# A fused block of attention and a quantized feed-forward part: last result stored in two column halves, first q stack made in halves, down units given buffers of their own, last tile shared out over more engines

## What was changed

The store of the last tile's result is split into two column halves, computed by two VectorE operations and sent on the queues of SyncE and ScalarE. In the last tile, VectorE does one `h_back` and one `h_low` that GpSimd did. The q stack of chunk 0 is copied in two halves of the heads, the first on a semaphore of its own, and the maximum scores of chunk 0 go by heads first; they wait for the second half at step 8. The normalisation of chunk 1 moves from ScalarE to VectorE, behind the first gate maxima, whose weights now come in a load of their own. `v_product(0)` moves ahead of chunk 1's transposes, GpSimd does two `q_low` before the statistics of chunk 1, and ScalarE issues the up weights and scales Wo the second time after the first `q_out` of chunk 1. Chunk 0 now does 8 instead of 16 q products ahead of its scores. Three units of w_down get transposed into spare columns, and their slots are loaded again at once.

```diff
@@ -90,7 +90,10 @@
         ql = sb("ql", [P, KT, CH], f16, ph)
-        am = sb("w_maxima", [P, 2 * FT * XB + KT * FB], f32, ph)
+        PAD = 1024 - 2 * FT * XB
+        am_all = sb("w_maxima", [P, PAD + 2 * FT * XB + KT * FB], f32, ph)
+        am = am_all[:, PAD:]
+        down_across = [am_all[:, 512 * n:512 * n + 512].bitcast(f16) for n in range(2)]
         wr = sb("w_recip", [P, 6 * XB], f32, ph)
...
@@ -214,6 +221,7 @@
         every = [w for chunk in units for w in chunk]
+        scratch = {2 * FT: 0, units[5][3].u: 0, units[5][4].u: 1}
 
...
@@ -231,6 +239,9 @@
             return bank[2 + n % (2 if i == last and n >= 8 else 4)]
+
+        def token_and_heads(i, n):
+            return divmod(n, HG) if i >= 1 else (n % TC, n // TC)
 
...
@@ -289,14 +300,22 @@
 
+                def landed(w):
+
+                    if w.u in scratch:
+                        return down_across[scratch[w.u]][:, 0:2 * w.width]
+                    return raw[w.slot][:].bitcast(f16)[:, 0:2 * w.width]
+
                 def cross_unit(w):
...
                     sp.wait_ge(s["w_lo"], w.u + 1)
+                    if w.u == units[5][3].u:
+                        sp.wait_ge(w_st[units[4][-1].slot], 16 * stores(units[4][-1]))
                     hl = parts[w.part][:, 0:2 * w.width]
                     if w.down:
-                        dst = raw[w.slot][:].bitcast(f16)[:, 0:2 * w.width].rearrange("p (b n) -> p b n", n=P)
+                        dst = landed(w).rearrange("p (b n) -> p b n", n=P)
                     else:
...
@@ -317,11 +336,11 @@
                             cross_unit(out_[n])
-                            if not out_[n].down and n < len(in_):
+                            if (not out_[n].down or out_[n].u in scratch) and n < len(in_):
                                 load_unit(in_[n])
...
                             store_unit(out_[n - 1])
-                        if 2 <= n < len(out_) + 2 and n - 2 < len(in_) and out_[n - 2].down:
+                        if 2 <= n and n - 2 < len(in_) and out_[n - 2].down and out_[n - 2].u not in scratch:
                             sp.wait_ge(w_st[n - 2], 16 * stores(out_[n - 2]))
...
@@ -340,6 +359,8 @@
                         sp.wait_ge(s["xt_ps"], KT * (i + 2))
+                        if i == 0:
+                            sp.wait_ge(qs_dma[0], stacked(0))
                         sp.dma_start(xc[:], xchunk(x_rows, row_of(i + 2))).then_inc(x_in, 16)
...
@@ -371,11 +392,13 @@
                         store(i - 1, 2)
-                    residual(i, 0)
+                    if i < last - 1:
+                        residual(i, 0)
                     if i >= 1:
...
                         tiles.transposed(sp, 0, i - last + 1, i - last + 1)
+                        residual(i, 0)
                     residual(i, 1)
...
@@ -384,10 +407,22 @@
                 stack_k(2, kl)
-                stack_zero(0)
+                stack_zero(0, qs_half)
+                def stack_half(a, r, src):
+
+                    for g in range(G):
+                        h = g + G * 2 * a
+                        sp.dma_start(qs[0][DK * r:DK * r + DK, h:h + G + 1:G, :],
+                                     src[DK * g:DK * g + DK, 2 * a:2 * a + 2, :]).then_inc((qs_half, qs_dma[0])[a], 16)
+
+                sp.wait_ge(s["qh_ok"], 2)
+                stack_half(0, 0, qh)
+                sp.wait_ge(s["ql_ok"], 2)
+                stack_half(0, 1, ql)
+                stack_half(0, 2, qh)
                 sp.wait_ge(s["qh_ok"], KT)
-                stack_rows(0, 0, qh)
-                stack_rows(0, 2, qh)
+                stack_half(1, 0, qh)
+                stack_half(1, 2, qh)
                 for i in range(NCH):
...
@@ -579,9 +614,9 @@
 
-                norm_stats(1)
                 q_low(0, 0)
                 q_low(0, 1)
+                norm_stats(1)
                 q_low(0, 2)
...
@@ -689,7 +724,9 @@
                     p = i % 2
-                    t, hg = divmod(n, HG)
+                    t, hg = token_and_heads(i, n)
+                    if i == 0 and n == 8:
+                        pe.wait_ge(qs_dma[0], stacked(0))
                     if i == last and n >= 10:
...
@@ -800,19 +837,23 @@
                     if i < last:
+                        if i == 0:
+                            v_product(0)
                         transposes(i + 1)
                         if i == 0:
-                            v_product(0)
                             maxima_across(3, bank[7], mx[:, 5:8])
                             pe.wait_ge(s["qf_ok"], KT)
-                            q_product(1, 0, 4)
+                            q_product(1, 0, 6)
                             maxima_everywhere(3, bank[7], 3)
-                            q_product(1, 4, 16)
+                            q_product(1, 6, 8)
                         else:
...
                             pe.wait_ge(s["ks_dma"], 16 * 3 * G)
-                    pe.wait_ge(qs_dma[i % 2], STACK * (i // 2 + 1))
+                    if i >= 1:
+                        pe.wait_ge(qs_dma[i % 2], stacked(i))
+                    else:
+                        pe.wait_ge(qs_half, STACK)
                     for n in range(TC * HG):
...
@@ -821,10 +862,8 @@
                         if i < last:
-                            if i >= 1:
-                                q_product(i + 1, 16 + n * 2, 18 + n * 2)
-                            else:
-                                q_product(1, 16 + 3 * n // 2, 16 + 3 * (n + 1) // 2)
+                            first = 16 if i >= 1 else 8
+                            q_product(i + 1, first + n * 2, first + n * 2 + 2)
                         elif n >= 4:
...
@@ -919,20 +958,17 @@
                 a.copy(kh, kf).then_inc(s["k_h"], 1)
-                act.dma_start(gu_raw[:, 0, :, :], w_gate.rearrange("(t p) n -> p t n", p=P)).then_inc(ld_raw[0], 16)
+                for t0, t1, done in ((0, 5, ld_raw[0]), (5, FT, gate_late)):
+                    act.dma_start(gu_raw[:, 0, t0:t1, :], w_gate.rearrange("(t p) n -> p t n", p=P)[:, t0:t1, :]
+                                  ).then_inc(done, 16)
 
...
 
-                def normalised(i):
-                    act.wait_ge(s["shift_ok"], i + 1)
-                    if i == 1:
-                        act.wait_ge(s["xt_ps"], KT)
-                    for t in range(TC):
-                        a.activation(xc[:, t, :], (x_next if i == 1 else xc)[:, t, :], ACT.Identity, bias=shift[:, t:t + 1],
-                                     scale=rstd[:, t:t + 1]).then_inc(s["xn_ok"], 1)
-
-                normalised(0)
+                act.wait_ge(s["shift_ok"], 1)
+                for t in range(TC):
+                    a.activation(xc[:, t, :], xc[:, t, :], ACT.Identity, bias=shift[:, t:t + 1], scale=rstd[:, t:t + 1]
+                                 ).then_inc(s["xn_ok"], 1)
                 act.wait_ge(s["fac_ok"], 2)
...
@@ -997,11 +1033,15 @@
                             for g in range(G):
-                                act.dma_start(qs[0][DK:2 * DK, g:H:G, :], ql[DK * g:DK * g + DK, :, :]).then_inc(qs_dma[0], 16)
+                                h = g + 2 * G
+                                act.dma_start(qs[0][DK:2 * DK, h:h + G + 1:G, :], ql[DK * g:DK * g + DK, 2:KT, :]
+                                              ).then_inc(qs_dma[0], 16)
+                            act.wait_ge(s["fac_ok"], 4)
+                            a.activation(woh[:], wo_raw, ACT.Copy, scale=cwo).then_inc(s["wsplit_h"], 1)
+                            q_out(1, 0)
                             act.dma_start(gu_raw[:, 1, :, :], w_up.rearrange("(t p) n -> p t n", p=P)
                                           ).then_inc(ld_raw[1], 16)
-                            act.wait_ge(s["fac_ok"], 4)
-                            a.activation(woh[:], wo_raw, ACT.Copy, scale=cwo).then_inc(s["wsplit_h"], 1)
+                            v_scaled(0)
                             act.wait_ge(s["wsplit_h"], 3)
...
@@ -1010,10 +1050,8 @@
                             a.copy(bo_hi, bo_b).then_inc(s["bo_ok"], 1)
-                        q_out(i + 1, 0)
-                        if i == 0:
-                            v_scaled(0)
-                        else:
+                        if i >= 1:
+                            q_out(i + 1, 0)
                             rd_high(i - 1)
...
@@ -1087,8 +1125,6 @@
                     q_out(0, mt)
-                    if mt == 1:
-                        normalised(1)
                 for i in range(NCH):
...
@@ -1137,8 +1173,10 @@
                     dve.wait_ge(s["shift_ok"], i + 1)
+                    if i == 1:
+                        dve.wait_ge(s["xt_ps"], KT)
                     for t in range(TC):
-                        d.tensor_scalar(xc[:, t, :], xc[:, t, :], rstd[:, t:t + 1], shift[:, t:t + 1],
+                        d.tensor_scalar(xc[:, t, :], (x_next if i == 1 else xc)[:, t, :], rstd[:, t:t + 1], shift[:, t:t + 1],
```

(76 more changed lines are left out.)

## The computation

```python
def xattn(q, k, v):
    qh, kh, vh = heads(q @ Wq + bq), heads(k @ Wk + bk), heads(v @ Wv + bv)
    attn = softmax(einsum("bhqd,bhkd->bhqk", qh, kh) / sqrt(32))
    return concat(einsum("bhqk,bhkd->bhqd", attn, vh)) @ Wo + bo

def fp4_linear(x, w):          # blocks of 16 along the last axis
    return einsum("bsk,nk->bsn", fp4_quant_dequant(x), fp4_quant_dequant(w))

x = x + tanh(g_xattn[0]) * xattn(layernorm(x), ctx, ctx)
n = layernorm(x)
h = silu(fp4_linear(n, w_gate)) * fp4_linear(n, w_up)
x = x + tanh(g_ffn[0]) * fp4_linear(h, w_down)
```

## Baseline

| what | before |
|---|---|
| median of 3 runs | 1059.99 us |
| the profiled execution | 1059.13 us, span 1057.3 us |
| TensorE (PE) busy | 1030.3 us, 97% of the span |
| VectorE (DVE) busy | 916.4 us, 87% |
| GpSimd (POOL) busy | 537.2 us, 51% |
| ScalarE (ACT) busy | 454.5 us, 43% |
| `h_back` on POOL, mean of 96 | 985 ns |
| `h_low` on POOL, mean of 96 | 1074 ns |
| `h_high` on ACT, mean of 96 | 583 ns |
| one `maximum` on DVE, mean of 128 | 685 ns |

### Its profile

How to read it: one execution, slowest core, us unless ns; L and a number is a source line. 1 busy time by engine, 2 the same in 40 slices (tenths; PEclk the granted TensorE clock), 3 DMA queues, 4 the chain that set the end, 5 groups by cost and what they waited for, 6 DMA issues and landing times.

```text
span 1057.3 us, 18548 instructions
## 1 busy us (share of the span) xinstructions
PE 1030.3 (97%) x6416; PEld 515.4 (49%) x6416; DVE 916.4 (87%) x1958; ACT 454.5 (43%) x754; POOL 537.2 (51%) x587
## 2 busy tenths in 40 slices
PE   6899999999999999999999999999999999999998
PEld 4445545545455544444444444444444444444443
DVE  6789999898897589999998999889998999899974
ACT  4764665766665533333333333333333333333331
POOL 5466487696585144454445444544354434543442
PEclk8999999999999999999999999999999999999999
DMA  8757777877787733333323333333324233423232
GB/s 300 214 157 261 183 190 172 196 200 183 191 207 165 227 87 79 86 90 81 96 68 91 81 78 86 85 87 76 88 77 94 67 97 77 92 70 97 57 79 74
DMA packets 229404, 131.77 MB, mean 125 GB/s; under 512 B 179037, under 2 KB 196201, under 8 KB 229098
## 3 DMA queue, kind: packets, MB, share of 16 engines
q1 hardware_dynamic: 225106, 124.56, 46.6%
q10 hardware_dynamic: 4248, 6.56, 1.9%
HBM read 57.42 MB, written 19.66 MB: 73 GB/s over the span
## 4 chain that ended last, share of the span: by engine, by line
PE 75%; DVE 10%; POOL 5%; issue 4%; ACT 3%; DMA 2%; ACTq 1%; SPq 0%; POOLq 0%; DVEq 0%
PE bank L1769 37%; PE bank L1815 19%; PE bank L670 5%; PE bank L752 5%; PE bank L780 2%; PE bank L703 2%; PE bank L786 2%; PE bank L766 2%; DVE nm L1154 1%; POOL ohl L472 1%; DMA xc<-in_x_dram 1%; ACT probs_out L1076 1%; POOL h L1727 1%; DVE st L1123 1%; PE bank L648 1%
## 5 line engine op out<-in xcount | busy, mean ns | idle before, releaser
L1769 PE MATMUL bank<-gate_up,qf 128*128 128x512 f16 (+1 forms) x2304 | 463.9, 361 | 0.0
L1769 PEld LDWEIGHTS bank<-gate_up,qf 128*128 128x128 f16 x2304 | 224.7, 98 | 231.2 <-issue 0.4
L1815 PE MATMUL bank<-down_w,h_across 128*128 128x512 f16 x1056 | 233.1, 379 | 2.2 <-DMA h_across<-h_parts 1.4
L1727 POOL TENSOR_TENSOR h<-h,hsn 128x512 f32<-128x512 f32 (+1 forms) x96 | 93.2, 985 | 139.8 <-DVE hsn L1967 139.8
L1815 PEld LDWEIGHTS bank<-down_w,h_across 128*128 128x128 f16 x1056 | 103.1, 98 | 124.0 <-DVE yr L1973 1.8
L1868 ACT ACTIVATE bank<-h 128x512 f32<-128x512 f32 (+1 forms) x96 | 54.3, 565 | 232.0 <-DVE h L1937 228.1
L1735 POOL TENSOR_TENSOR h_parts<-h,h_parts 128x512 f16<-128x512 f32 (+1 forms) x96 | 101.8, 1074 | 0.0
L1859 ACT CAST h_parts<-h 128x512 f16<-128x512 f32 (+1 forms) x96 | 55.9, 583 | 101.4 <-POOL h L1727 101.4
L1154 DVE TENSOR_REDUCE nm<-bank 128x4 f32<-128x512 f32 x128 | 82.6, 685 | 9.7 <-PE bank L703 9.4
L1550 POOL TENSOR_TENSOR xc<-xc,xs 128x512 f32<-128x512 f32 x32 | 33.9, 1058 | 109.9 <-DVE xc L1545 109.9
L1917 DVE TENSOR_TENSOR h<-sg,bank 128x512 f32<-128x512 f32 (+1 forms) x96 | 61.1, 636 | 26.8 <-ACT sg L1848 26.8
(11 more groups left out here) (205 smaller groups left out, 1589.4 us busy)
## 6 DMA issues: line engine op xcount, KB each, us to landing
qs<-qh SPq DMA_DIRECT2D x64, 128.0 KB
xr<-in_x_dram SPq DMA_DIRECT2D x16, 512.0 KB, 4.3
x_after_attention<-xr SPq DMA_DIRECT2D x32, 256.0 KB, 3.0
xc<-x_after_attention SPq DMA_DIRECT2D x32, 256.0 KB, 3.0
yr<-x_after_attention SPq DMA_DIRECT2D x32, 256.0 KB, 3.0
out_dram<-yr SPq DMA_DIRECT2D x32, 256.0 KB, 2.0
xc<-in_x_dram SPq DMA_DIRECT2D x6, 1024.0 KB, 5.2
qs<-ql SPq DMA_DIRECT2D x28, 128.0 KB
```

The source lines that it names most:

```text
L1727: g.tensor_tensor(blocks(hb[p][:, a:b]), blocks(hb[p][:, a:b]), per_block(hsn[:, a // BLK:b // BLK], WIDE[c] // BLK), ALU.mult).then_inc(s ...
L1769: m = nc.tensor.matmul(bank[banks_of(i, c)[half]][:, 0:WIDE[c]], xt[:, a, :], w[:, kt, col:col + WIDE[c]], start=k == 0, stop=k == 3 * KT - 1)
L1815: m = mm(out_bank(i)[:], across(ft, h, i), w[:, ft, :], start=ft == 0 and n == 0, stop=ft == FT - 1 and n == 2)
```

## Measured

The kernel after the change takes 1054.2 us (median of 5 runs, 1051.52 to 1055.21), against 1059.99 us before (5 runs, 1059.2 to 1061.45).

What follows compares the result with a forecast made beforehand. TensorE hardly waits between start and end, so only those can gain: 1.3 us at the start, 0.9 us at the end, 0.4 us for a steadier TensorE start; 1059.99 - 2.6 = 1057.4 us, range 1054.8 to 1060.0 us.

Steps and rivals of the forecast that it cites:

- The early scores count for little: Start, chunk 0: scores can start several us earlier with halves, but VectorE's sixteen maxima behind them end at 58.37 us.
- The gate maxima of 2.8 us move into idle time: Start, VectorE: the gate maxima of 2.81 us ahead of the first row maximum now fill time in which it was idle.
- the normalisation on VectorE takes 1.5 us back: Start: VectorE takes over the normalisation, 2.93 us on ScalarE, so chunk 1's transposes and split come about 1.5 us later.
- the first maximum comes 1.8 us earlier: Start, VectorE: net of gate maxima and normalisation, the first row maximum of chunk 0 comes about 1.8 us earlier.
- ScalarE gives some back: Start: Wo's copies, 2.00 us each, and the up weights' issue delay chunk 1's second q tile, needed for the last scores.
- 1.3 us are kept: Start: what remains of the 1.8 us earlier first maximum after ScalarE gives some back, 1.3 us.
- The other way that I named: Slower case: late normalisation and second q tile lose 2 us at start, end returns 0.5 us; 1061.5 us; chance of slower 0.08.
- 0.4 us for a steadier start of TensorE: Start: a steadier start of TensorE saves 0.4 us, added to the 2.2 us from start and end.
- Nothing for the down units: Middle: the removed waits of the down units count for nothing, since TensorE bounds the middle.
- 0.9 us at the end: Last tile: sharing it out saves about 0.7 of TensorE's 1.38 us wait; halved store 0.3 us, less 0.1 us; sum 0.9 us.

## Afterwards

### Why the prediction was wrong

The main cause of the gain is at the start, in what ScalarE does first, together with a first row maximum that comes earlier. Before, ScalarE copied Wo twice and split bo ahead of rounding the first q tile of chunk 1, so that TensorE waited for this tile with six of sixteen row maxima done, and the other ten, 6.1 us of VectorE, came behind. The change puts this tile ahead of the second copy and of the split and rounds it 4.5 us earlier (46.35 instead of 50.82 us), and chunk 0's row maxima are transposed at 54.62 instead of 58.42 us. With ScalarE's order alone put back, the kernel took 1058.14 instead of 1054.2 us, and the start, from the third q tile of chunk 0 to that transposition, 30.0 instead of 26.4 us (29.8 before the change). So this order is needed for the whole gain of the start, but it is not enough: alone on the kernel before, it brought 0.5 us of the start and 1.8 us of time. The other part is the first maximum, 2.8 us earlier when counted from that q tile. With the gate maxima put back in front of it the start took 28.7 us (1056.12 us in four runs, a loss of time that is not clear of the scatter).

The second cause is in the middle: three units of w_down have buffers of their own, so that later units load at once. Without them it took 1057.34 us. The two losses, 3.9 and 3.1 us, come to 7.0 us against the 5.8 us that the change saves (4.7 to 7.9 us by its interval); single executions of one kernel lie 3 to 8 us apart, so the shares are known to about 2 us each. Of the 3.2 us beyond the forecast, 1.7 us are at the start; the rest is the middle, forecast at nothing, less the 0.6 us by which the end fell short.

Step by step:

- *The early scores count for little, because VectorE's sixteen maxima set the end.* Half right. With the q stack in one piece again the kernel took 1053.78 us: half a stack earlier is worth nothing that can be measured. But sixteen maxima are 9.8 us of VectorE, and before the change they took 11.5 us, since TensorE's waits for q tiles and its low clock held them up; 10.9 us after it, and 14.5 us with ScalarE's order alone put back.
- *The gate maxima of 2.8 us move into idle time, and the normalisation on VectorE takes 1.5 us back; the first maximum comes 1.8 us earlier.* The direction was right, the size was not: the first maximum came at 43.67 instead of 46.84 us, 3.2 us earlier, of which 0.4 us were there at the third q tile. The normalisation cost next to nothing: the split of chunk 1 starts at 38.53 instead of 37.97 us, 0.6 us later (1.0 us when counted from the third q tile) and not 1.5 us, and with the normalisation back on ScalarE, and the stack in one piece, the kernel took 1053.63 us.
- *ScalarE gives some back, since Wo's copy and the up weights stand between the first and the second q tile, and 1.3 us are kept.* This is the step that failed. I counted the second q tile as a loss, which took 1.8 us down to 1.3, and never priced the first one, for which TensorE had been waiting; without its early rounding nothing of the earlier first maximum reached the end of the start (30.0 us). The second tile was ready at 52.95 us, earlier than the 53.50 us of before, because the operations between the two are the ones that had stood ahead of both; the last maximum did wait 1.15 us for it, but the stretch of the sixteen maxima became 0.6 us shorter, where 0.5 us were counted as given back. The start gave 3.4 us and not 1.7 us (1.3 and the 0.4 us for a steadier start). The other way that I named, a start slower by 2 us because the second q tile waits for both copies of Wo, rested on the same reading.
- *0.4 us for a steadier start of TensorE.* The mechanism was there: before, TensorE stalled 2.2 us ahead of the scores and was granted 0.56 of its clock from 47.7 to 51.6 us; after, it kept the full clock. The 0.4 us had no row behind them, and what the clock is worth by itself was not measured, nor which move took the stall away. It is one reason why the parts do not add up: with ScalarE's order alone on the kernel before, the stall of 2.0 us and the low clock stayed, and the kernel took 1057.99 us, 1.8 us under the kernel before beside it.
- *Nothing for the down units, since TensorE bounds the middle.* Wrong. Without the own buffers the kernel took 1057.34 us, 3.1 us more. TensorE was busy 97% of the span, but 1.24 us of its idle time in chunk 5 came from them: GpSimd waited 3.99 us for a unit of w_down, its part of the statistics came late, so VectorE's normalisation of 3.6 us fell in front of the copy that TensorE waited for. With own buffers the stretch from chunk 5 to chunk 7 took 79.8 to 82.6 us in seven kernels, without them 83.3 to 83.6 us in three. In the profiled execution of the changed kernel only 0.9 us of it shows; small waits for ScalarE and GpSimd (0.5 and 1.0 us) stand there instead. Why they come in some executions and not in others stays open.
- *0.9 us at the end.* Too much: 0.3 us, in all traces with the changed end. The wait ahead of the last tile's products fell by 0.27 us and not 0.7 us, and halving the store and its result gave less than 0.1 us. The shared-out work did not come for nothing: GpSimd's first operation on the hidden row took 1.56 us beside VectorE's, where two of them had taken 2.08 us together.

### What to carry to other kernels

When work is moved on an engine that is idle on average, look first for what another engine is waiting for in its queue, and price the first consumer as well as the last; here the gain of the start, the better part of the whole, hung on one q tile put ahead of 4 us of housekeeping. Two early starts that feed one pipeline have to be judged together: either alone leaves the other's wait, and a stall of 2 us can cost TensorE's clock behind it. A high busy share of the bounding engine does not make a late load harmless: follow the load through the queues of the engines that handle it, and see whether a piece of work falls in front of something that the bounding engine needs.

### What the runs showed of the hardware

- GpSimd is slowed while VectorE reads two operands from SBUF. The scaling of 512 columns took GpSimd 1.04 us while VectorE worked with one operand in PSUM (`bank`), and 1.56 us while VectorE did a scaling with both operands in SBUF (0.69 us); that of 384 columns took 0.84 us with VectorE idle and 1.29 us beside VectorE's 0.95 us subtraction with both operands in SBUF. Timeline, 1033 to 1048 us, before and after:

```profile
1040.26 2.08 POOL L1727 TENSOR_TENSOR h<-h,hsn 128x512 f32<-128x512 f32 x2 [11.36 <-DVE hsn L1967]
...
1040.68 0.56 DVE L1950 SCALAR_TENSOR_TENSOR h<-bank,h 128x384 f32<-128x384 f32 x1
...
1043.41 0.84 POOL L1727 TENSOR_TENSOR h<-h,hsn 128x384 f32<-128x384 f32 x1
```

```profile
1035.65 0.69 DVE L2034 TENSOR_TENSOR h<-h,hsn 128x512 f32<-128x512 f32 x1
1035.69 1.56 POOL L1774 TENSOR_TENSOR h<-h,hsn 128x512 f32<-128x512 f32 x1 [11.36 <-DVE hsn L2021]
...
1037.98 0.95 DVE L2040 TENSOR_TENSOR h_parts<-h,h_parts 128x512 f16<-128x512 f32 x1
...
1038.33 1.29 POOL L1774 TENSOR_TENSOR h<-h,hsn 128x384 f32<-128x384 f32 x1
```

  The Trainium skill, SBUF — State Buffer, section "Who interferes with whom", says that a VectorE instruction with two SBUF inputs contends with a GpSimd instruction that reads SBUF. These rows agree, with 0.52 and 0.45 us lost; one execution of each kernel shows it.
- Halving a store of 256 KB over two queues brought less than 0.1 us: the time from the last product to the end went from 3.27 to 3.23 us, with spans given to 0.1 us.
